# Last layer of a four-layer kernel: output rows scattered by GpSimd to token order instead of gathered

## The chip, the cores and the metric

One core of a Trainium2 chip runs the whole kernel as one program. The metric is the device time of an execution in microseconds (us); the figure for a kernel is the median over its runs.

## The reference, cut to what matters

Four layers, each with attention and a feed-forward part, work on 2048 tokens of 256 numbers. The change lies in the feed-forward part of the last layer, a mixture of 16 experts beside a shared expert. Each token goes to its two best experts:

```
shared  = (silu(x @ sfc1.T) * (x @ sfc2.T)) @ sfc3.T
logits  = x @ gate_w.T
top_w, top_idx = top_k(logits, 2);  top_w = softmax(top_w)
moe[t]  = sum over its two experts e of  top_w * (silu(x[t] @ w1[e].T) @ w2[e].T)
out     = residual + tanh(g) * (moe + shared)
```

## The kernel before, in words

Tokens stand in 16 tiles of 128 (one token per partition); `xn(t)` is tile t of the normalised input XN, `xs(t)` of the residual X. Every engine runs its own list of instructions in order, and all waits are written out by hand on semaphores; a DMA raises its semaphore by 16 when it has landed.

The last layer's experts run so. VectorE works out for each token and choice a slot: all slots of an expert stand together, padded to whole blocks of 128, at most NB3 = 47 blocks. GpSimd scatters the 16 tiles twice (32 indirect DMAs, line 2738) to the DRAM buffer `xb3` at the rows of `f3_SLI`; there is no more than one in flight per semaphore of four. Meanwhile the first half of the shared expert runs (`pe_shared` for c = 0, 1). Then comes the loop over the 47 blocks. Of a block j:

- SP loads 128 rows of `xb3` into one of four buffers `f3_XG` (line 2526), once the turn of block j - 4 is done; in SP's list the load of block j + 4 stands ahead of the store of block j - 2.
- TensorE turns the block (line 2610), ScalarE keeps the turned block (line 2666), TensorE multiplies by the expert's first weights (`up`, through `mm`, line 149), ScalarE takes the sigmoid (line 2676), VectorE multiplies (line 2713), TensorE turns again (`lift`, line 2627), VectorE copies (line 2720), TensorE multiplies by the second weights (`down`, line 149), and ScalarE keeps the output in one of three buffers `f3_Y` (line 2684).
- SP stores the output to the DRAM buffer `yb3` (line 2537). ScalarE waits for the store of three blocks back before it writes a buffer again.

The steps overlap: in one turn of the loop TensorE does `up` of block j, the turn of block j + 2, `lift` of block j - 1 and `down` of block j - 2. A `down` needs the output before the last one kept.

After the loop TensorE waits until all 47 outputs are kept and runs the second half of the shared expert (c = 2, 3). GpSimd, once all stores have landed, gathers the outputs by slot back to the tokens' order into `f3_G` (32 indirect DMAs, line 826); `f3_G` lies where the experts' weights were. VectorE finishes the shared expert's sums (lines 2571, 2573, 2577) and in between adds the two experts' outputs of each tile, weighted, to the residual (`dve_experts`, line 2591, each tile after its gathers); SP stores the result (line 2762).

At the start SP fills `xb0`, `xb1` and `xb3` with zeros (`sp_blank`, line 229), as padding rows must hold something. The helper `settle` makes an engine wait for the end of its own instruction before it goes on. A rotation of that kind stands also where GpSimd works out a token's scale (lines 159, 160, 165, 166). Other lines named below: 2704 is VectorE's cast of the slots; 999 are the scatters of the first layer and 870 a rounding step of VectorE there; 436 a reduction at the start.

Of the kernel before, what the change touches and what calls it, by code (L numbers as in the profile page):

```python
# [6 lines left out]
ALU = mybir.AluOpType  # L7
ACT = mybir.ActivationFunctionType
AX = mybir.AxisListType
F32 = mybir.dt.float32  # L10
# [3 lines left out]
U32 = mybir.dt.uint32  # L14
I8 = mybir.dt.int8

NT = 16
CAP = 538
NB1, NB3 = 23, 47
RXA = 34 * 128  # L20
STAGES = 8
NEG = -1e30
# [30 lines left out]
def settle(e, own, ins):  # L53

    own.n += 1
    ins.then_inc(own.sem, 1)
    e.wait_ge(own.sem, own.n)


def bc(ap, axis, n):  # L60
    v = ap.unsqueeze(axis)
    shape = list(v.shape)
    shape[axis] = n
    return v.broadcast_to(shape)
# [13 lines left out]
def build(nc, d, out):  # L78
    with ExitStack() as ctx:
# [6 lines left out]
        def sem(name):  # L86
            return ctx.enter_context(nc.semaphore(name))
# [3 lines left out]

        dve, act, pool = Own(sem("dve")), Own(sem("act")), Own(sem("pool"))

        def dram(name, rows):
            return nc.dram_tensor(name, [rows, 256], F32, kind="Internal").ap()

        xb0, yb0 = dram("xb0", RXA), dram("yb0", 8 * CAP)
        xb1, yb1 = dram("xb1", NB1 * 128), dram("yb1", NB1 * 128)
        xb3, yb3 = dram("xb3", NB3 * 128), dram("yb3", NB3 * 128)

        def view(off, *dims, mem=arena):
            n = int(np.prod(dims))
            v = mem[:, off:off + n]
            if len(dims) == 1:
                return v
            names = "abcdef"[:len(dims)]
            return v.rearrange(f"p ({' '.join(names)}) -> p {' '.join(names)}",
                               **{k: s for k, s in zip(names, dims)})
# [2 lines left out]
            return view(off, *dims, mem=rounded)  # L111

        X = view(0, NT, 256)
        XN = view(4096, NT, 256)
        oXT, oAW, oW, oR, oC = 8192, 12288, 16384, 32768, 49152
        XT = view(oXT, 2, 2048)
        oS = oC + NCST
        cst = lambda n: view(oC + CST[n][0], CST[n][1])
# [11 lines left out]
        NBD = view(oT + 201, 1)  # L130
# [3 lines left out]
        onb = view(oT + 314, 64).bitcast(BF16)  # L134
        assert oT + 394 <= 53200
        ident, ones = cst("ident"), cst("ones")
        xn = lambda t: XN[:, t, :]
        xs = lambda t: X[:, t, :]

        s_w3, s_fx = sem("w3_in"), sem("x_out")  # L140
# [27 lines left out]
        def dve_norm(e, n, t, src=xs):  # L168
            e.wait_ge(s_rs, n)
            e.tensor_scalar(xn(t), src(t), MV[:, t, 0:1], RS[:, t:t + 1], ALU.subtract, ALU.mult).then_inc(s_xn, 1)  # L170
# [51 lines left out]

        def sp_blank(e):
            e.wait_ge(s_zsrc, 1)
            for buf, rows in ((xb0, RXA), (xb1, NB1 * 128), (xb3, NB3 * 128)):
                bv = buf.rearrange("(a p) n -> p a n", p=128)
                for a in range(0, rows // 128, 16):
                    k = min(16, rows // 128 - a)
                    e.dma_start(bv[:, a:a + k, :], bc(view(z_tile, 256), 1, k)).then_inc(s_zero, 16)

        def act_begin(e):
            e.wait_ge(s_const, 48)
            e.activation(TG, view(oS, 8), ACT.Tanh).then_inc(s_gate, 1)

        def pool_begin(e):
            e.memset(view(z_tile, 256), 0.0).then_inc(s_zsrc, 1)
            e.wait_ge(s_const, 48)
            for t in range(NT):
                pool_rstd(e, t + 1, t)

        def dve_begin(e):
            e.wait_ge(s_const, 48)
            e.tensor_copy(idb, ident)
            e.tensor_copy(onb, ones).then_inc(s_bf, 1)
            for t in range(NT):
                e.wait_ge(s_xin[t // 4], 16)
                dve_stats(e, t)
                if t:
                    dve_norm(e, t, t - 1)
            dve_norm(e, NT, NT - 1)  # L250
            e.wait_ge(s_gate, 1)

        def pe_begin(e):
# [13 lines left out]
        RC = view(oR + 7544, 2, 16)  # L267
        ON = view(oXT, 2, 256)
        OT = view(oXT + 512, 2, 2, 128)
        RST8 = view(oR + 7936, 64)  # L270
        ETS = [view(oR + 8192, 8, 1024), view(oW + 8192, 8, 1024)]
        OT0, RC0 = view(oXT, 2, 2, 512), view(oXT + 2048, 2, 512)
        SXA = view(oR + 8192, 2, 1024)
# [10 lines left out]
        s_vs, s_te, s_ea, s_ed = sem("v_scaled"), sem("e_turned"), sem("e_kept_a"), sem("e_kept_d")  # L284
        s_pv, s_on, s_to, s_ot, s_wo = sem("values"), sem("o_normed"), sem("o_turned"), sem("o_kept"), sem("o_prod")
        s_late, s_rb = sem("late_in"), sem("divisors_spread")

        def weights(L):
            return view(oAW + 2048 * (L % 2), 4, 2, 256)
# [535 lines left out]
        def pool_gather(e, buf, idx, col, dst, s):  # L825
            e.indirect_dma_start(dst, None, buf, bass.IndirectOffsetOnAxis(idx[:, col:col + 1], 0)).then_inc(s_gth[s], 16)  # L826
# [1685 lines left out]
        f3_SLOT, f3_SLI = view(f3_w + 3488, 32), view(f3_w + 3520, 32).bitcast(U32)  # L2512
        f3_S1 = view(f3_w + 3600, 2, 512)
        f3_q = f3_w + 4624
        f3_XG, f3_XGT, f3_H = view(f3_q, 4, 256), view(f3_q + 1024, 3, 2, 128), view(f3_q + 1792, 2, 128)
        f3_HTT, f3_Y, f3_SGM = view(f3_q + 2048, 2, 128), view(f3_q + 2304, 3, 256), view(f3_q + 3072, 2, 128)
        f3_G = view(oW + 4096, 32, 256)
        s_sg, s_hs = sem("shared_gate"), sem("shared_h")
        GTH3 = (224,) * 4 + (96,) * 4
        RIN3, ROUT3 = (320, 304, 0, 0), (416, 384, 208)  # L2520

        def sp_ffn3(e):
            def load(j):
                if j >= 4:
                    e.wait_ge(s_bt, 23 + j - 3)
                e.dma_start(f3_XG[:, j % 4, :], xb3[128 * j:128 * j + 128, :]).then_inc(s_rin[j % 4], 16)

            for s in range(4):
                e.wait_ge(s_gth[s], GTH3[s])
            for j in range(4):  # L2530
                load(j)
            for j in range(NB3 + 2):
                if j + 4 < NB3:
                    load(j + 4)
                if j >= 2:
                    e.wait_ge(s_bo, 23 + j - 1)
                    e.dma_start(yb3[128 * (j - 2):128 * (j - 2) + 128, :], f3_Y[:, (j - 2) % 3, :]).then_inc(
                        s_rout[(j - 2) % 3], 16)

        def pe_shared(e, c):  # L2540
            for f in range(4):
# [44 lines left out]
        def dve_experts(e, t):  # L2586

            e.wait_ge(s_yd, 40 + t + 1)
            for k in range(2):
                e.wait_ge(s_gth[(2 * t + k) % 8], GTH3[(2 * t + k) % 8] + 16 * (t // 4 + 1))  # L2590
                m = e.scalar_tensor_tensor(out=xs(t), in0=f3_G[:, 2 * t + k, :], scalar=f3_W12[:, k, t:t + 1], in1=xs(t),
                                           op0=ALU.mult, op1=ALU.add)
                if k == 0:
                    settle(e, dve, m)
            m.then_inc(s_fx, 1)
# [60 lines left out]
        def act_ffn3(e):  # L2656
            e.wait_ge(s_gx, 3)
            e.activation(f3_GW, f3_GW, ACT.Exp).then_inc(s_ge, 1)
            for c in range(2):
                act_shared(e, c)  # L2660

            def keep(j):
                e.wait_ge(s_bt, 23 + j + 1)
                if j >= 3:
                    e.wait_ge(s_bu, 46 + j - 2)
                e.activation(f3_XGT[:, j % 3, :, :].rearrange("p k n -> p (k n)"), psum[:, j % 2, 0:256],
                             ACT.Copy).then_inc(s_bx, 1)

            keep(0)
            keep(1)  # L2670
            for j in range(NB3 + 2):
                if j < NB3:
                    e.wait_ge(s_bu, 46 + j + 1)
                    if j >= 2:
                        e.wait_ge(s_bh_, 23 + j - 1)
                    e.activation(f3_SGM[:, j % 2, :], psum[:, 2 + j % 2, 0:128], ACT.Sigmoid).then_inc(s_bg, 1)
                if j + 2 < NB3:
                    keep(j + 2)
                if j >= 2:
                    y = j - 2  # L2680
                    e.wait_ge(s_bd, 23 + y + 1)
                    if y >= 3:
                        e.wait_ge(s_rout[y % 3], ROUT3[y % 3] + 16 * (y // 3))
                    e.activation(f3_Y[:, y % 3, :], psum[:, 6 + y % 2, 0:256], ACT.Copy).then_inc(s_bo, 1)
            for c in range(2, 4):
                act_shared(e, c)

        def dve_ffn3(e):
# [40 lines left out]
            for t in range(12, NT):  # L2729
                dve_experts(e, t)  # L2730

        def pool_ffn3(e):
            e.wait_ge(s_slot, 5)
            e.wait_ge(s_xn, 113 + NT)
            for c in range(32):
                if c >= 4:
                    e.wait_ge(s_gth[c % 4], 96 + 16 * (c // 4))
                e.indirect_dma_start(
                    xb3, bass.IndirectOffsetOnAxis(f3_SLI[:, c:c + 1], 0), xn(c % NT), None,
                    bounds_check=NB3 * 128 - 1, oob_is_err=False).then_inc(s_gth[c % 4], 16)  # L2740
            e.wait_ge(s_bu, 46 + NB3)
            e.wait_ge(s_bd, 23 + NB3)
            for s in range(3):
                e.wait_ge(s_rout[s], ROUT3[s] + 16 * len(range(s, NB3, 3)))
            for t in range(NT):
                for k in range(2):
                    n = 2 * t + k - 4
                    if n >= 0:
                        e.wait_ge(s_gth[n % 8], GTH3[n % 8] + 16 * (n // 8 + 1))
                    pool_gather(e, yb3, f3_SLI, NT * k + t, f3_G[:, 2 * t + k, :], (2 * t + k) % 8)  # L2750

        s_out = sem("out")
# [216 lines left out]
```

## Time and profile before

| | us |
|---|---|
| median of 3 runs | 2112.36 |
| lowest and highest | 2111.26 and 2114.41 |
| the profiled execution | 2113.82 |
| its span in the trace | 2111.9 |
| TensorE busy in the span | 1768.2 (84%) |
| VectorE, ScalarE, GpSimd busy | 1150.9, 892.0, 848.7 |

The span is the time from the first to the last recorded instruction. The engines are PE (TensorE; PEld its weight loads), DVE (VectorE), ACT (ScalarE), POOL (GpSimd) and SP, which only issues DMAs (SPq). A name like L2591 is a line of the kernel. "Idle before" with an engine's name behind it says how long an engine stood still before an instruction, and what ended it. The clock of TensorE is given as a share of 2.4 GHz. A DMA's instruction shows its issue; the time to landing is given by itself.

### The profile page before, as it was taken

How to read it: one execution, taken by the hardware profiler on the slowest of the kernel's cores; microseconds unless marked ns; L12 is line 12 of the kernel's file. 1: busy time of each engine (PE TensorE's matmuls, PEld its weight loads, DVE VectorE, ACT ScalarE, POOL GpSimd, SP SyncE). 2: the span in 40 equal slices, each digit the busy share in tenths (PEclk: the TensorE clock that was granted, in tenths of full speed). 3: DMA queues.
4: the chain of work that ended last, by engine and by line, in shares of the span. 5: the costliest groups of instructions: out<-in, count | busy, mean ns of one | idle time of the engine just before them, and what ended most of it. 6: DMA issues, size and time to landing. Idle time of an engine off the chain costs nothing.

```text
span 2111.9 us, 25765 instructions
## 1 busy us (share of the span) xinstructions
PE 1768.2 (84%) x9054; PEld 1083.5 (51%) x9054; DVE 1150.9 (54%) x2207; ACT 892.0 (42%) x1397; POOL 848.7 (40%) x792
## 2 busy tenths in 40 slices
PE   6937999938966988866996887899999989996998
PEld 3426889815744222253553455555455545554664
DVE  4743554365877566651223498555565555545335
ACT  3313443213358877721221455445555345431361
POOL 2170000073487544421002354365665555673305
PEclk9767999968987999987998898799999999998999
DMA  9221332030000000061111100000000000002354
GB/s 370 83 103 59 121 120 77 22 100 1 1 19 1 1 6 6 6 260 50 36 36 59 51 1 1 30 1 0 1 1 0 1 1 0 1 22 88 120 155 129
DMA packets 60987, 113.06 MB, mean 54 GB/s; under 512 B 8229, under 2 KB 51688, under 8 KB 58304
## 3 DMA queue, kind: packets, MB, share of 16 engines
q1 hardware_dynamic: 53184, 90.87, 12.4%
q0 software_dynamic: 7680, 20.57, 3.1%
q8 instruction: 75, 1.23, 0.2%
q14 instruction: 48, 0.39, 0.1%
HBM read 71.18 MB, written 39.80 MB: 53 GB/s over the span
## 4 chain that ended last, share of the span: by engine, by line
PE 68%; DVE 12%; POOL 8%; ACT 5%; issue 5%; DMA 2%; SPq 0%; POOLq 0%; ACTq 0%; DVEq 0%
PE psum L149 64%; POOL arena L1730 3%; DVE arena L2263 2%; POOL arena L826 2%; ACT arena L1520 2%; DVE arena L2327 1%; DVE arena L170 1%; POOL xb L999 1%; POOL arena L1739 1%; DVE arena L2270 1%; DVE arena L154 1%; DMA arena<-xb 1%; PE psum L647 1%; DVE rounded L870 1%; ACT rounded L2164 1%
## 5 line engine op out<-in xcount | busy, mean ns | idle before, releaser
L149 PE MATMUL psum<-arena 128*64 128x512 f32 (+21 forms) x5109 | 1193.6, 462 | 145.3 <-DVE arena L1639 21.2
L149 PEld LDWEIGHTS psum<-arena 128*128 128x128 f32 (+8 forms) x5109 | 566.2, 165 | 655.7 <-issue 433.6
L149 PE MATMUL psum<-rounded 128*128 128x270 f32 (+6 forms) x2688 | 493.0, 337 | 27.6 <-DVE rounded L870 19.6
L149 PEld LDWEIGHTS psum<-rounded 128*128 128x128 f32 (+3 forms) x2688 | 385.0, 190 | 137.1 <-issue 48.0
L2355 POOL TENSOR_TENSOR arena<-arena 128x1024 f32<-128x1024 f32 (+1 forms) x112 | 265.8, 2373 | 135.2 <-ACT arena L2305 133.0
L826 POOL DMA_INDIRECT arena<-yb,arena x80 | 78.1, 976 | 517.5 <-DMA yb<-arena 494.8
L2305 ACT ACTIVATE arena<-psum 128x1024 f32<-128x1024 f32 x144 | 147.4, 1024 | 180.2 <-PE psum L149 179.6
L2263 DVE TENSOR_REDUCE arena<-psum 128x1 f32<-128x512 f32 x256 | 163.5, 682 | 94.9 <-PE psum L149 93.8
L1520 ACT ACTIVATE arena<-psum,arena 128x1024 f32<-128x1024 f32 (+1 forms) x192 | 156.5, 910 | 48.4 <-PE psum L149 48.3
L1746 POOL TENSOR_TENSOR arena<-arena 128x256 f32<-128x256 f32 x128 | 95.5, 770 | 119.2 <-ACT arena L1520 118.5
L1042 ACT ACTIVATE arena<-psum,arena 128x540 f32<-128x540 f32 x64 | 45.5, 711 | 129.3 <-PE psum L149 126.6
L870 DVE SCALAR_TENSOR_TENSOR rounded<-arena,rounded 128x540 fp32r<-128x540 f32 (+1 forms) x96 | 81.8, 884 | 33.4 <-ACT rounded L1048 32.3
L159 POOL TENSOR_SCALAR arena<-arena 128x1 f32<-128x1 f32 x97 | 21.3, 220 | 191.1 <-DVE arena L155 158.5
L2201 DVE SCALAR_TENSOR_TENSOR rounded<-psum,rounded 64x512 fp32r<-64x512 f32 (+1 forms) x80 | 47.6, 595 | 77.0 <-ACT rounded L2179 51.0
L189 PE MATMUL psum<-arena 128*128 128x128 f32 x192 | 30.6, 296 | 54.8 <-DVE arena L170 52.5
L197 ACT ACTIVATE arena<-psum 128x512 f32<-128x512 f32 x48 | 27.3, 596 | 106.5 <-PE psum L189 106.5
L2352 POOL TENSOR_TENSOR arena<-arena 128x1024 f32<-128x1024 f32 x16 | 38.0, 2376 | 82.2 <-ACT arena L2305 82.2
L1106 DVE TENSOR_TENSOR arena<-psum,arena 128x256 f32<-128x256 f32 (+1 forms) x40 | 16.9, 422 | 94.7 <-PE psum L149 94.7
L170 DVE TENSOR_SCALAR arena<-arena 128x256 f32<-128x256 f32 x128 | 62.8, 505 | 6.5 <-POOL arena L160 6.0
L2327 DVE RECIPROCAL arena<-arena 128x128 f32<-128x128 f32 x64 | 58.9, 936 | 7.1 <-ACT arena L2188 6.8
L1652 DVE RECIPROCAL arena<-psum 128x512 f32<-128x512 f32 x16 | 53.7, 3357 | 15.9 <-PE psum L149 15.3
L189 PEld LDWEIGHTS psum<-arena 128*128 128x128 f32 x192 | 23.3, 152 | 70.4 <-DVE arena L170 59.8
(266 smaller groups left out, 1887.5 us busy)
## 6 DMA issues: line engine op xcount, KB each, us to landing
arena<-in_w SPq DMA_DIRECT2D x8, 2048.0 KB, 8.4
yb<-arena SPq DMA_DIRECT2D x102, 128.0 KB
xb<-arena SPq DMA_DIRECT2D x5, 2048.0 KB, 17.7
arena<-xb SPq DMA_DIRECT2D x70, 128.0 KB, 2.2
arena<-in_w1u SPq DMA_DIRECT2D x4, 2048.0 KB, 14.5
arena<-xb SPq DMA_DIRECT2D x8, 512.0 KB
arena<-in_w1d SPq DMA_DIRECT2D x1, 4096.0 KB, 12.1
arena<-in_w3b SPq DMA_DIRECT2D x2, 2048.0 KB, 7.7
```

The lines of the kernel that those rows point to most:

```text
L149: return e.matmul(o, l, r, start=start, stop=stop, skip_group_check=True)
L170: e.tensor_scalar(xn(t), src(t), MV[:, t, 0:1], RS[:, t:t + 1], ALU.subtract, ALU.mult).then_inc(s_xn, 1)
L189: m = e.transpose(pt[:, t, k, :], src(2 * i + t)[:, 128 * k:128 * k + 128], ident)
L826: e.indirect_dma_start(dst, None, buf, bass.IndirectOffsetOnAxis(idx[:, col:col + 1], 0)).then_inc(s_gth[s], 16)
L870: e.scalar_tensor_tensor(out=dst, in0=src, scalar=1.0, in1=hi, op0=ALU.mult, op1=ALU.subtract).then_inc(sig, 1)
L1520: e.activation(PT[:, u % 3, 2 * h:2 * h + 2, 0:n], psum[:, bk:bk + 2, 0:n], ACT.Exp, bias=NBD[:, 0:1]).then_inc(s_ae, 1)
L1730: e.tensor_tensor(RSH[:, t % 4, :], RSH[:, t % 4, :], cst("nhalf")[:, 0:1].broadcast_to([128, 20]), ALU.pow).then_inc(s_rh, 1)
L1746: e.tensor_tensor(PT[:, u % 3, 2 * h:2 * h + 2, 0:128], PT[:, u % 3, 2 * h:2 * h + 2, 0:128], bc(cst("caus"), 1, 2), ALU.mult).then_inc(s_ ...
L2263: m = e.tensor_reduce(x3_MX[:, t, a, c:c + 1], psum[:, bk, :], AX.X, ALU.max)
L2305: e.activation(x3_P[0:rows, g % 4].rearrange("p a n -> p (a n)"), psum[0:rows, bk:bk + 2, :].rearrange("p a n -> p (a n)"), ACT.Exp, scale ...
L2327: e.reciprocal(x3_RC[:, 128 * i:128 * i + 128], x3_SM[:, 128 * i:128 * i + 128]).then_inc(s_rc3, 1)
L2355: m = e.tensor_tensor(ac, ac, x3_P[0:rows, g % 4], ALU.add)
```

## The change

Each token row gets two more numbers at its end, so that rows are 258 numbers long, in XN, in `xb3` and in the four input buffers. They carry the row's place in the tokens' order, 256 t + 2 p + k for tile t, partition p and choice k, less 8192 (GONE). They are written once at the kernel's start; GpSimd adds 1 to them between the scatters of the first and of the second choice (two instructions, at columns 16 and 28). Padding rows hold zeros, so that their place is 8192 after GONE is added back.

In the block loop GpSimd reads the place column of each block, two blocks ahead (`pool_ids3`: wait for the load, add 8192 and convert to an integer, wait for the end, raise `s_ids`), and scatters the 128 kept outputs to the DRAM buffer `yt3`, which is in the tokens' order; places beyond 4095 are dropped. SP no longer stores outputs; its load of block j waits in addition until the place column of block j - 4 is read. ScalarE waits for the scatter of three blocks back. After the loop, when all scatters have landed, SP loads `f3_G` with seven plain DMAs of 1, 1, 2, 2, 2, 4 and 4 tiles; VectorE waits for them where it waited for the gathers. The order of work on TensorE, ScalarE and VectorE is as before.

```diff
+RW, GONE = 258, 8192
...
-        xb3, yb3 = dram("xb3", NB3 * 128), dram("yb3", NB3 * 128)
+        xb3, yt3 = dram("xb3", NB3 * 128, RW), dram("yt3", 2 * 128 * NT)
...
-        XN = view(4096, NT, 256)
-        oXT, oAW, oW, oR, oC = 8192, 12288, 16384, 32768, 49152
+        XN = view(4096, NT, RW)
+        IDS = XN[:, :, 256:258]
+        oXT, oAW, oW, oR, oC = 8224, 12320, 16416, 32800, 49184
...
-        xn = lambda t: XN[:, t, :]
+        xn = lambda t: XN[:, t, 0:256]
...
             dve_norm(e, NT, NT - 1)
+            settle(e, dve, e.tensor_reduce(NBD, cst("tri"), AX.X, ALU.add))
+            settle(e, dve, e.tensor_scalar(NBD, NBD, 2.0, GONE + 2.0, ALU.mult, ALU.add))
+            e.tensor_scalar(IDS, bc(cst("iota")[:, 0:NT], 2, 2), 256.0, NBD, ALU.mult, ALU.subtract)
...
-        RIN3, ROUT3 = (320, 304, 0, 0), (416, 384, 208)
+        RIN3, IDS3 = (320, 304, 0, 0), 0
+
+        BACK3_TILES = {0: 1, 1: 1, 2: 2, 4: 2, 6: 2, 8: 4, 12: 4}
+        BACK3 = dict(zip(BACK3_TILES, list(zip(s_rout, (432, 400, 224))) + list(zip(s_rin, (528, 512, 208, 192)))))
...
                 if j >= 4:
                     e.wait_ge(s_bt, 23 + j - 3)
+                    e.wait_ge(s_ids, IDS3 + j - 3)
                 e.dma_start(f3_XG[:, j % 4, :], xb3[128 * j:128 * j + 128, :]).then_inc(s_rin[j % 4], 16)
...
-            for j in range(NB3 + 2):
-                if j + 4 < NB3:
-                    load(j + 4)
-                if j >= 2:
-                    e.wait_ge(s_bo, 23 + j - 1)
-                    e.dma_start(yb3[128 * (j - 2):128 * (j - 2) + 128, :], f3_Y[:, (j - 2) % 3, :]).then_inc(
-                        s_rout[(j - 2) % 3], 16)
+            for j in range(4, NB3):
+                load(j)
+            e.wait_ge(s_bu, 46 + NB3)
+            e.wait_ge(s_bd, 23 + NB3)
+            for s in range(3):
+                e.wait_ge(s_gth[4 + s], GTH3[4 + s] + 16 * len(range(s, NB3, 3)))
+            for t, (sm, n) in BACK3.items():
+                c = BACK3_TILES[t]
+                e.dma_start(f3_G[:, 2 * t:2 * t + 2 * c, :].rearrange("p (t k) n -> p t (k n)", t=c),
+                            yt3[256 * t:256 * t + 256 * c, :].rearrange("(t p k) n -> p t (k n)", t=c, k=2)).then_inc(sm, 16)
...
             e.wait_ge(s_yd, 40 + t + 1)
+            if t in BACK3:
+                e.wait_ge(*BACK3[t])
             for k in range(2):
-                e.wait_ge(s_gth[(2 * t + k) % 8], GTH3[(2 * t + k) % 8] + 16 * (t // 4 + 1))
...
                     if y >= 3:
-                        e.wait_ge(s_rout[y % 3], ROUT3[y % 3] + 16 * (y // 3))
+                        e.wait_ge(s_gth[4 + y % 3], GTH3[4 + y % 3] + 16 * (y // 3))
...
+        def pool_ids3(e, j):
+            e.wait_ge(s_rin[j % 4], RIN3[j % 4] + 16 * (j // 4 + 1))
+            settle(e, pool, e.tensor_scalar(f3_ID[:, j:j + 1], f3_XG[:, j % 4, 256:257], float(GONE), None, ALU.add))
+            e.sem_inc(s_ids, 1)
+
         def pool_ffn3(e):
...
+                if c in (16, 28):
+                    v = IDS[:, 0:12, :] if c == 16 else IDS[:, 12:16, :]
+                    settle(e, pool, e.tensor_scalar(v, v, 1.0, None, ALU.add))
                 e.indirect_dma_start(
-                    xb3, bass.IndirectOffsetOnAxis(f3_SLI[:, c:c + 1], 0), xn(c % NT), None,
+                    xb3, bass.IndirectOffsetOnAxis(f3_SLI[:, c:c + 1], 0), XN[:, c % NT, :], None,
...
-            for t in range(NT):
-                for k in range(2):
-                    n = 2 * t + k - 4
-                    if n >= 0:
-                        e.wait_ge(s_gth[n % 8], GTH3[n % 8] + 16 * (n // 8 + 1))
-                    pool_gather(e, yb3, f3_SLI, NT * k + t, f3_G[:, 2 * t + k, :], (2 * t + k) % 8)
-
+            for j in range(2):
+                pool_ids3(e, j)
+            for j in range(NB3):
+                if j + 2 < NB3:
+                    pool_ids3(e, j + 2)
+                e.wait_ge(s_bo, 23 + j + 1)
+                e.indirect_dma_start(
+                    yt3, bass.IndirectOffsetOnAxis(f3_ID[:, j:j + 1], 0), f3_Y[:, j % 3, :], None,
+                    bounds_check=2 * 128 * NT - 1, oob_is_err=False).then_inc(s_gth[4 + j % 3], 16)
```

## Rows read from the trace of the kernel before

**Rows 1.** Chain of work that ended last, closing stage: start us, us, what

```profile
2060.90 13.99 PE psum L149 x32
...
2097.49 7.19 PE psum L149 x32
```

**Rows 2.** Timeline of GpSimd, last gather: start us, us, engine, line, operation

```profile
2102.37 1.10 POOL L826 DMA_INDIRECT arena<-yb,arena  x1 [0.30 <-issue]
```

**Rows 3.** DMA issues: operation, count, KB each, median us to landing

```profile
arena<-xb SPq DMA_DIRECT2D x70, 128.0 KB, 2.2
...
arena<-in_w3b SPq DMA_DIRECT2D x2, 2048.0 KB, 7.7
...
xb<-arena POOLq DMA_INDIRECT x80, 2.4
arena<-yb,arena POOLq DMA_INDIRECT x80, 2.8
```

**Rows 4.** Timeline of VectorE, the first expert sums

```profile
2087.05 1.98 DVE L2591 SCALAR_TENSOR_TENSOR arena<-arena 128x256 f32<-128x256 f32 x4
```

**Rows 5.** Busy time by stretch: the block loop (columns in the first line)

```profile
core 0: us, PE busy (x) PEld busy (x) DVE busy (x) ACT busy (x) POOL busy (x), PEclk, DMA share, GB/s
...
1983.00:2060.00 77.00, 69.97 (x419) 50.36 (x419) 23.33 (x94) 45.78 (x140) 0.00 (x0) 1.00 0.50 150
```

**Rows 6.** Timeline of one step of the block loop

```profile
2004.85 0.38 PE L2610 MATMUL psum<-arena 128*128 128x128 f32 x2
...
2005.81 0.38 ACT L2684 ACTIVATE arena<-psum 128x256 f32<-128x256 f32 x1 [0.16 <-PE psum L149]
...
2006.59 0.43 SPq L2526 DMA_DIRECT2D arena<-xb  x1
```

**Rows 7.** Timeline of ScalarE: the first output kept, and the last two

```profile
1987.87 0.38 ACT L2684 ACTIVATE arena<-psum 128x256 f32<-128x256 f32 x1 [0.16 <-PE psum L149]
...
2059.80 0.90 ACT L2684 ACTIVATE arena<-psum 128x256 f32<-128x256 f32 x2 [0.74 <-PE psum L149]
```

**Rows 8.** Waits in the block loop: us in total, times, longest us

```profile
PEld psum L2610 <- DMA arena<-xb: 1.1, 4, 0.4
```

**Rows 9.** Timeline ahead of the token scatters: VectorE's cast, the first scatter

```profile
1935.52 0.18 DVE L2704 CAST arena<-arena 128x32 uint32<-128x32 f32 x1
...
1936.52 1.11 POOL L2738 DMA_INDIRECT xb<-arena  x1 [20.25 <-DVE arena L2704]
```

**Rows 10.** Timeline of GpSimd in an earlier layer: computations between gathers

```profile
437.97 0.95 POOL L826 DMA_INDIRECT arena<-yb,arena  x1 [0.30 <-issue]
438.99 0.20 POOL L165 TENSOR_SCALAR arena<-arena 128x4 f32<-128x4 f32 x1
...
440.58 1.04 POOL L826 DMA_INDIRECT arena<-yb,arena  x1 [0.19 <-issue]
```

**Rows 11.** Timeline: the last token scatter, the first loads, the first two turns

```profile
1976.32 0.97 POOL L2738 DMA_INDIRECT xb<-arena  x1 [0.30 <-issue]
...
1978.81 6.48 SPq L2526 DMA_DIRECT2D arena<-xb  x7
...
1982.31 0.60 PE L2610 MATMUL psum<-arena 128*128 128x128 f32 x4
```

**Rows 12.** Busy time by stretch (columns as in rows 5): two stretches

```profile
80.00:100.00 20.00, 18.83 (x107) 10.42 (x111) 16.80 (x38) 3.59 (x7) 5.62 (x15) 0.91 0.00 1
...
620.00:640.00 20.00, 14.54 (x97) 10.54 (x96) 19.45 (x62) 17.29 (x25) 19.33 (x13) 0.74 0.00 1
```

**Rows 13.** Timeline of VectorE near the start

```profile
44.05 2.35 DVE L436 TENSOR_REDUCE arena<-psum 128x1 f32<-128x1024 f32 x2 [12.81 <-PE psum L149]
```

**Rows 14.** Timelines: indirect DMAs beside work of VectorE, first layer and closing stage

```profile
136.37 4.55 DVE L870 SCALAR_TENSOR_TENSOR rounded<-arena,rounded 128x1024 fp32r<-128x1024 f32 x4
136.44 5.33 POOL L999 DMA_INDIRECT xb<-arena  x1 [0.30 <-issue]
...
2066.96 0.69 DVE L2571 TENSOR_TENSOR arena<-psum,arena 128x512 f32<-128x512 f32 x1 [1.58 <-ACT arena L2565]
2067.12 0.95 POOL L826 DMA_INDIRECT arena<-yb,arena  x1 [0.30 <-issue]
```

More of the change, by code:

```diff
@@ L92, in build, with dram @@
         dve, act, pool = Own(sem("dve")), Own(sem("act")), Own(sem("pool"))
-        def dram(name, rows):
-            return nc.dram_tensor(name, [rows, 256], F32, kind="Internal").ap()
+        def dram(name, rows, n=256):
+            return nc.dram_tensor(name, [rows, n], F32, kind="Internal").ap()
         xb0, yb0 = dram("xb0", RXA), dram("yb0", 8 * CAP)
         xb1, yb1 = dram("xb1", NB1 * 128), dram("yb1", NB1 * 128)
-        xb3, yb3 = dram("xb3", NB3 * 128), dram("yb3", NB3 * 128)
+        xb3, yt3 = dram("xb3", NB3 * 128, RW), dram("yt3", 2 * 128 * NT)
         def view(off, *dims, mem=arena):
@@ L224, in sp_blank @@
             e.wait_ge(s_zsrc, 1)
-            for buf, rows in ((xb0, RXA), (xb1, NB1 * 128), (xb3, NB3 * 128)):
+            for buf, rows, n in ((xb0, RXA, 256), (xb1, NB1 * 128, 256), (xb3, NB3 * 128, RW)):
                 bv = buf.rearrange("(a p) n -> p a n", p=128)
@@ L228, in sp_blank @@
                     k = min(16, rows // 128 - a)
-                    e.dma_start(bv[:, a:a + k, :], bc(view(z_tile, 256), 1, k)).then_inc(s_zero, 16)
+                    e.dma_start(bv[:, a:a + k, :], bc(view(z_tile, n), 1, k)).then_inc(s_zero, 16)
         def act_begin(e):
@@ L235, in pool_begin @@
         def pool_begin(e):
-            e.memset(view(z_tile, 256), 0.0).then_inc(s_zsrc, 1)
+            e.memset(view(z_tile, RW), 0.0).then_inc(s_zsrc, 1)
             e.wait_ge(s_const, 48)
@@ L269, in build @@
         OT = view(oXT + 512, 2, 2, 128)
-        RST8 = view(oR + 7936, 64)
+        RST8 = view(oR + 7944, 64)
         ETS = [view(oR + 8192, 8, 1024), view(oW + 8192, 8, 1024)]
@@ L286, in build @@
         s_late, s_rb = sem("late_in"), sem("divisors_spread")
+        s_ids = sem("rows_ids_read")
         def weights(L):
@@ L2514, in build @@
         f3_q = f3_w + 4624
-        f3_XG, f3_XGT, f3_H = view(f3_q, 4, 256), view(f3_q + 1024, 3, 2, 128), view(f3_q + 1792, 2, 128)
-        f3_HTT, f3_Y, f3_SGM = view(f3_q + 2048, 2, 128), view(f3_q + 2304, 3, 256), view(f3_q + 3072, 2, 128)
+        f3_XG, f3_XGT, f3_H = view(f3_q, 4, RW), view(f3_q + 1032, 3, 2, 128), view(f3_q + 1800, 2, 128)
+        f3_HTT, f3_Y, f3_SGM = view(f3_q + 2056, 2, 128), view(f3_q + 2312, 3, 256), view(f3_q + 3080, 2, 128)
+        f3_ID = view(f3_q + 3336, NB3).bitcast(U32)
         f3_G = view(oW + 4096, 32, 256)
@@ L2737, in pool_ffn3 @@
                     e.wait_ge(s_gth[c % 4], 96 + 16 * (c // 4))
+                if c in (16, 28):
+                    v = IDS[:, 0:12, :] if c == 16 else IDS[:, 12:16, :]
+                    settle(e, pool, e.tensor_scalar(v, v, 1.0, None, ALU.add))
                 e.indirect_dma_start(
-                    xb3, bass.IndirectOffsetOnAxis(f3_SLI[:, c:c + 1], 0), xn(c % NT), None,
+                    xb3, bass.IndirectOffsetOnAxis(f3_SLI[:, c:c + 1], 0), XN[:, c % NT, :], None,
                     bounds_check=NB3 * 128 - 1, oob_is_err=False).then_inc(s_gth[c % 4], 16)
[L2741 to L2744, printed above, removed]
-            for t in range(NT):
-                for k in range(2):
-                    n = 2 * t + k - 4
-                    if n >= 0:
-                        e.wait_ge(s_gth[n % 8], GTH3[n % 8] + 16 * (n // 8 + 1))
-                    pool_gather(e, yb3, f3_SLI, NT * k + t, f3_G[:, 2 * t + k, :], (2 * t + k) % 8)
+            for j in range(2):
[7 more added lines that the diff above has]
+                    bounds_check=2 * 128 * NT - 1, oob_is_err=False).then_inc(s_gth[4 + j % 3], 16)
         s_out = sem("out")
```

## The prediction, made before the change was run

> **What bounds the kernel now.** I read the end first. In the chain of waits [rows 1] the last layer's closing stage runs on TensorE's own matmuls from 2060.90 to 2104.7 us, and only then do VectorE's expert sums end it. The 32 gathers lie beside that: GpSimd's timeline has the last one starting at 2102.37 [rows 2], and a gather lands 2.8 us after its issue [rows 3], so about 2105.2, yet VectorE's first expert sums start at 2087.05 straight behind their own engine's work, with no wait [rows 4], and the chain names no gather. So the gathers that the change removes end no wait. A gain can't come from there unless TensorE's stage itself shrinks, and it is not touched.
>
> Then the block loop before it, since the new scatters go there. GpSimd does nothing in it, TensorE is busy 70.0 of 77 us at granted clock 1.00 (2.4 GHz) [rows 5]. One block [rows 6]: the turn of the block two ahead starts at 2004.85, ScalarE keeps the output of the block two behind at 2005.81 and ends it at 2006.19 (1.34 us after the turn), and SP issues the load of the block four ahead of the loop's at 2006.59. The first output is kept at 1988.25, the last at 2060.70 [rows 7]: 46 steps of 1.575 us. A load lands 2.2 us after its issue [rows 3], and TensorE waits for loads 1.1 us in all [rows 8]: the ring of four input buffers is just long enough.
>
> **The change part by part.** My sum stands against the profiled execution, 2113.8 us (span 2111.9), 1.5 above the median of 2112.4.
>
> *Removed: gathers and output writes by SP.* Worth 0 at the end, as above. SP's lighter queue can save at most the 1.1 us of [rows 8].
>
> *Added: per block on GpSimd a wait for the input, a one-column addition whose end it waits for, a semaphore increment, a wait for the kept output, and an indirect scatter.* This is the step that counts, because these run in order and hold up two things: ScalarE may overwrite an output buffer only when the scatter three blocks back has landed, and SP may load a block only when the id four blocks back was read, which is queued behind the scatter seven blocks back.
> - The scatter takes 1.11 us when it is the first after a wait [rows 9] and 0.97 in a series [rows 11]; a gather right behind a computation takes 1.04 [rows 10]. I take 1.05.
> - From its end to the next addition 0.07, the addition 0.20 [rows 10].
> - The increment has no row on GpSimd; between 0 and 0.1, I take 0.05.
> - A scatter whose wait has only just ended starts late: VectorE's cast ends at 1935.70, the first scatter starts at 1936.52, 0.82 us [rows 9]. In a series this preparation lies beside the scatter before it. Here GpSimd's sequencer stands at the end of the addition, which itself runs behind the scatter, so nothing is prepared ahead. Bounds: 0.19, the start behind a computation that nothing waited for (the last gather of [rows 10]), and 0.82. I take 0.82, since the wait is there in every block.
>
> Sum: 1.05 + 0.07 + 0.20 + 0.05 + 0.82 = 2.19 us a block. That is more than 1.575, so GpSimd becomes the loop's pace. One discount: only 4096 of the 47 x 128 = 6016 rows have a place; the others carry an id outside the bound. No row prices a scatter that drops rows. Between nothing saved and a third of the scatter (0.33), I take 0.05, since each id is still read: 2.14.
>
> The end of the loop: the first scatter starts 0.82 after 1988.25, at 1989.1. Output 46 needs the landing of scatter 43: 1989.1 + 43 x 2.14 = 2081.1, landing 2.4 later [rows 3], 2083.5, and 0.4 to keep the output: 2083.9 against 2060.7. That is **+23.2 us**, and TensorE's closing stage starts so much later.
>
> The ring of loads, taken by itself: from turn to kept output 1.34, to the scatter's start 0.82, scatter 1.05, addition and increment 0.32, SP's and TensorE's waking 0.1 (estimate), landing 2.2: 5.83 us over three blocks, 1.94 a block. It is below 2.14, so it does not add; it is the floor if GpSimd is quicker than I think.
>
> *The token scatters get two additions (at columns 16 and 28).* Each makes the next scatter pay the preparation again: 0.07 + 0.20 + 0.82 in place of 0.30, and 0.08 more for the scatter, so 1.7 us for both. The last one starts at 1976.32 and the loads follow at 1978.81 [rows 11]; 1.7 later a block lands at 1982.7 and the second at 1983.2, where TensorE turned both from 1982.31 on. About **+0.5 us**.
>
> *Rows of 258 instead of 256 numbers.* The scatter prepares one row per index; taken as free (1032 against 1024 bytes). Bounds: nothing, or a second piece per row, which would double 0.97 us over 32 scatters, 31 us. All transfers shown have rows of whole kilobytes, so the nearest value is nothing. The blanking of the buffer is over long before use: the transfer engines are idle from 80 to 100 us [rows 12]. The three VectorE operations at the start lie in its 12.81 us of idle time ahead of 44.05 us [rows 13].
>
> *Added: seven plain loads, 4 MB, at the end.* They wait for the last scatter: 1989.1 + 46 x 2.14 + 2.4 = 2089.9. A 2 MB load lands in 7.7 us [rows 3], so all is there about 2106 and the first tile much sooner; VectorE wants it at 2087.05 + 23.7 = 2110.8. Cost 0. If that cover were gone, the 16 us of loading would stand ahead of the sums. SP's 16 stores of the result come after these seven issues and later than them.
>
> Total: 2113.8 + 23.2 + 0.5 = 2137.5, which against the median of the runs is **2136**.
>
> One rule speaks against putting scatters here. A scatter that began beside four VectorE operations with both inputs in SBUF took 5.33 us instead of 0.97, while these took 4.55; a gather beside an operation that reads PSUM took 0.95 [rows 14]. The loop's two VectorE operations read PSUM, so my sum has no such term. The Trainium skill, page "SBUF — State Buffer", section "SBUF: two separate sides", warns of this as a trap: GpSimd is locked out of the port through which it writes descriptors, and the cure is to issue from another queue. Read broadly it would lengthen every scatter of the loop; the rival below prices that from rows.
>
> **The rivals.**
> 1. *The ring of loads sets the pace, not GpSimd's chain.* For it: dropped rows may make scatters cheap. Against it: the addition's wait. It decides below 1.94 a block: 43 x (1.94 - 1.575) = 15.7, with 0.5 and less the 1.5 to the median about 2128; with scatters a third shorter 1.83 and 2124.
> 2. *VectorE holds up the scatters after all.* One operation per block, 0.25 us (23.3 us over 94 operations [rows 5]), one for one as in [rows 14]: 43 x 0.25 = 11 more, 2147. [...]
> 3. *TensorE's clock falls*, since it idles a quarter of each step. Against it, its granted clock is 1.00 now [rows 5]; for it, a stretch with 14.54 of 20 us busy got 0.74 [rows 12]. The loop would hardly notice (1.34 / 0.74 is 0.5 more on the ring, which stays near 2.14), but the closing stage's first group of 13.99 us would take 13.99 / 0.74 = 18.9, 4.9 more: 2141.
> 4. *Not slower:* GpSimd prepares the scatter while the addition runs, so a block costs it 1.05 + 0.07 + 0.20 + 0.19 = 1.51, under 1.575, and the loads still arrive in time. Decided at 1.575. For it: [rows 10]. Against it: the ring even then takes (5.83 - 0.63) / 3 = 1.73, unless loads land faster. It gives 2112.4 - 1.1 + 0.5, about 2112; a gain would need more than the 1.1 us that the loop waits for loads.
> 5. *A row of 258 is two pieces:* +31 at the scatters, about 2168.
>
> **How the numbers follow.** Forecast (GpSimd's chain, 2.0 to 2.4 a block, so 2130 to 2148) 0.60; ring 0.18; VectorE 0.04; clock 0.06; not slower 0.09; two pieces 0.03. The range 2122 to 2150 holds the first two and most of the clock and VectorE cases, and leaves out the last two. Within 0.2% (4.2 us, what a measurement can tell) come 0.07 from the fourth rival, faster 0.02; the rest is slower.
>
> **What would show it.** In the changed profile: steps of the kept outputs near 2.1 us; on GpSimd scatter, addition, and a gap of some 0.8 us in every block; ScalarE's keep of the output waiting for a transfer; a closing stage of unchanged length; loads landed well ahead of VectorE's sums. I am wrong if the gaps on GpSimd stay at 0.2 to 0.3, or if the steps are set by loads (TensorE's turn waiting in every block while GpSimd idles before its scatter).

## The result, and the profile after

The changed kernel takes **2143.25 us** (median of 6 runs, 2139.94 to 2145.73) against 2112.76 for the one before on the same chip: ratio 1.014, 95% interval 1.0124 to 1.0155, so slower by some 30 us. The forecast was 2136, its range 2122 to 2150. The profiled execution took 2145.68 us, its span is 2143.4 (before 2111.9): 31.5 us to be found.

First GpSimd in the block loop, where before it did nothing [rows 5]. Timeline of the changed kernel, GpSimd alone: start us, us, engine, line, operation, and in brackets the idle time ahead with what ended it (L2773 is the scatter, L2752 the addition):

```profile
1990.10 1.07 POOL L2773 DMA_INDIRECT yt<-arena  x1 [6.77 <-ACT arena L2700]
...
2003.29 1.06 POOL L2773 DMA_INDIRECT yt<-arena  x1 [0.87 <-POOL arena L2752]
2004.38 0.23 POOL L2752 TENSOR_SCALAR arena<-arena 128x1 uint32<-128x1 f32 x1
2005.48 1.05 POOL L2773 DMA_INDIRECT yt<-arena  x1 [0.87 <-POOL arena L2752]
...
2025.54 1.06 POOL L2773 DMA_INDIRECT yt<-arena  x1 [1.17 <-issue]
...
2028.96 1.05 POOL L2773 DMA_INDIRECT yt<-arena  x1 [2.10 <-issue]
...
2087.84 1.05 POOL L2773 DMA_INDIRECT yt<-arena  x1 [0.87 <-ACT arena L2700]
```

Scatter 1.05, 0.04, addition 0.23, and then 0.87 us in which GpSimd stands still behind its own addition: 2.195 us a block, where the outputs came every 1.575 before [rows 7]. From the scatter at 1990.10 to the one at 2087.84 are 43 steps in 97.74 us, 2.27 each; 37 of them are 2.19 to 2.21, the other six 2.49 to 3.42 and together 3.3 us too long.

The answer to [rows 7], timeline of ScalarE, the first and the last three outputs kept:

```profile
1988.93 0.38 ACT L2700 ACTIVATE arena<-psum 128x256 f32<-128x256 f32 x1 [0.31 <-PE psum L151]
...
2086.83 0.38 ACT L2700 ACTIVATE arena<-psum 128x256 f32<-128x256 f32 x1 [0.55 <-DMA yt<-arena]
2087.86 0.38 ACT L2700 ACTIVATE arena<-psum 128x256 f32<-128x256 f32 x1 [0.65 <-DMA yt<-arena]
2090.07 0.38 ACT L2700 ACTIVATE arena<-psum 128x256 f32<-128x256 f32 x1 [1.82 <-DMA yt<-arena]
```

From the first to the last output kept it is 101.14 us (1989.31 to 2090.45), before 72.45. That is 28.7 of the 31.5. The last output waits for the landing of scatter 43, issued at 2087.84.

Yet most waits on the way there look like another cause. Waits of the changed kernel in the loop (us in total, times, longest us), the answer to [rows 8]:

```profile
POOL yt L2773 <- POOL arena L2752: 29.6, 34, 0.9
...
PEld psum L2626 <- DMA arena<-xb: 19.9, 31, 1.7
...
PE psum L2626 <- DMA arena<-xb: 13.5, 27, 1.5
```

TensorE waits for loads (the weight load of the turn 19.9 us, 1.1 before), and ScalarE for landed scatters only three times, in the rows above. Read by itself this says "the loads are the bound". But a load of block j may be issued only after the addition for block j - 4, and that stands in GpSimd's list behind the scatter of block j - 7: a slow GpSimd shows up as late loads. Which of the two sets the pace, waits can't tell; the second experiment does.

The closing stage and its start, chain of waits (start us, us, what), then single rows of the timelines of SP and VectorE and two stretches (columns as in [rows 5]); these answer to [rows 1, 2, 4]:

```profile
2088.16 2.50 issue
2090.66 15.68 PE psum L151 x32
2107.18 20.92 PE psum L151 x64
2128.94 7.19 PE psum L151 x32
```

```profile
2094.89 3.64 SPq L2552 DMA_DIRECT2D arena<-yt  x7
...
2118.50 1.91 DVE L2607 SCALAR_TENSOR_TENSOR arena<-arena 128x256 f32<-128x256 f32 x4
```

```profile
1984.00:1990.00 6.00, 5.71 (x32) 5.29 (x33) 1.77 (x7) 2.91 (x9) 0.00 (x0) 0.72 0.19 50
...
2090.00:2107.00 17.00, 15.67 (x32) 6.59 (x32) 5.41 (x8) 2.77 (x5) 3.02 (x3) 0.90 0.67 224
```

The seven plain loads are issued from 2094.89 on, and the first sums start at 2118.50 without a wait, so they are hidden as the gathers were. But the first group of matmuls takes 15.68 instead of 13.99 us, at a mean granted clock of 0.90, so for a part of it the lower level of 1.2 GHz. The same is seen at the loop's start: 0.72 in 1984 to 1990 us. From the last output kept to the end are 52.95 us, before 51.2: 1.75 more.

Before the loop: the additions between the token scatters, timeline of GpSimd (L2763, L2764), and the first loads; these answer to [rows 9, 11]:

```profile
1935.52 1.10 POOL L2764 DMA_INDIRECT xb<-arena  x1 [20.25 <-DVE arena L2720]
...
1955.81 0.35 POOL L2763 TENSOR_SCALAR arena<-arena 128x24 f32<-128x24 f32 x1
1956.94 1.06 POOL L2764 DMA_INDIRECT xb<-arena  x1 [0.78 <-POOL arena L2763]
...
1977.14 0.98 POOL L2764 DMA_INDIRECT xb<-arena  x1 [0.30 <-issue]
```

```profile
1979.98 5.14 SPq L2538 DMA_DIRECT2D arena<-xb  x7
```

The scatters begin 1.0 us earlier than before in this execution and the last one 0.8 later, so the additions cost 1.8; the first output is kept 1.06 later. The sum: 28.7 + 1.75 + 1.06 = 31.5. Counted from the first scatter, the first output comes 53.79 us later, before 51.73, so the start costs 2.06. The 1.0 between the two figures isn't the change's: in the profiles of the eleven kernels run here the first scatter starts anywhere from 1933.9 to 1936.9 us, with the additions or without.

### The profile page after: what moved, and what is told of

Read it like the earlier page. It is cut to its first block, busy times and chain, and to the rows that moved or that the text cites. A ratio compares the mean times of both kernels' runs of the same rounds, so it can differ in the third digit from the quotient of the medians.

```text
span 2143.4 us, 25904 instructions
## 1 busy us (share of the span) xinstructions
PE 1782.3 (83%) x9054; PEld 1093.0 (51%) x9054; DVE 1154.4 (54%) x2210; ACT 892.9 (42%) x1397; POOL 879.2 (41%) x856
## 4 chain that ended last, share of the span: by engine, by line
PE 63%; DVE 11%; POOL 10%; issue 6%; ACT 6%; DMA 3%; SPq 0%; POOLq 0%; ACTq 0%; DVEq 0%
PE psum L151 60%; POOL arena L1736 3%; DVE arena L2269 2%; POOL arena L832 2%; ACT arena L1526 2%; POOL yt L2773 1%; DMA xb<-arena 1%; DMA arena<-xb 1%; DVE arena L2333 1%; POOL xb L1005 1%; DVE arena L172 1%; POOL arena L1745 1%; DVE arena L2276 1%; PE psum L653 1%; DVE rounded L876 1%
## 5 line engine op out<-in xcount | busy, mean ns | idle before, releaser
L151 PEld LDWEIGHTS psum<-arena 128*128 128x128 f32 (+8 forms) x5109 | 572.5, 166 | 658.7 <-issue 435.0
L832 POOL DMA_INDIRECT arena<-yb,arena x48 | 47.2, 984 | 421.8 <-DMA yb<-arena 408.5
L2773 POOL DMA_INDIRECT yt<-arena x47 | 49.5, 1053 | 49.0 <-POOL arena L2752 29.6
```

The source lines that it names most:

```text
L151: return e.matmul(o, l, r, start=start, stop=stop, skip_group_check=True)
L2773: e.indirect_dma_start(yt3, bass.IndirectOffsetOnAxis(f3_ID[:, j:j + 1], 0), f3_Y[:, j % 3, :], None, bounds_check=2 * 128 * NT - 1, oob_i ...
```

## The experiments

The theory: GpSimd's chain per block (scatter, addition, wait for the addition's end, preparation of the next scatter) paces the loop, and each other part is nearly free. The main rival: the ring of four input buffers.

**1. GpSimd doesn't wait for its own addition.** The scatter waits for a semaphore that the addition raises.

```diff
-            settle(e, pool, e.tensor_scalar(f3_ID[:, j:j + 1], f3_XG[:, j % 4, 256:257], float(GONE), None, ALU.add))
-            e.sem_inc(s_ids, 1)
+            e.tensor_scalar(f3_ID[:, j:j + 1], f3_XG[:, j % 4, 256:257], float(GONE), None, ALU.add).then_inc(s_ids, 1)
...
+                e.wait_ge(s_ids, j + 1)
                 e.wait_ge(s_bo, 23 + j + 1)
```

> GpSimd still reads each block's places, but the addition raises the semaphore itself and GpSimd waits for it only ahead of the scatter of that block, two blocks later. Theory (GpSimd's chain sets the pace, 2.20 us a block, of which 0.87 is the scatter's preparation, exposed because the sequencer stands at the addition's end): the gap ahead of a scatter falls to about 0.2 and the chain to 1.06 + 0.04 + 0.23 + 0.19 = 1.52. Then the ring of loads should take over: 1.34 + 0.82 + 1.06 + 0.32 + 0.1 + 2.0 (the loads now land in 2.0) = 5.64 over three blocks, 1.88 a block, so 43 x 0.32 = 14 us saved: 2129. If the ring plays no part, all 27 us come back: 2116. Rival (the ring was the pace all along): saves under 4 us, 2139 or more.

Measured: 2136.81 us, ratio 1.0108 (1.0084 to 1.0133). That is 6.4 us back, near neither figure of the theory. GpSimd's timeline shows the short chain at the start, and then how it breaks up:

```profile
1989.65 1.07 POOL L2773 DMA_INDIRECT yt<-arena  x1 [6.59 <-ACT arena L2700]
1990.75 0.24 POOL L2752 TENSOR_SCALAR arena<-arena 128x1 uint32<-128x1 f32 x1
1991.16 1.05 POOL L2773 DMA_INDIRECT yt<-arena  x1 [0.17 <-issue]
...
2010.53 1.06 POOL L2773 DMA_INDIRECT yt<-arena  x1 [1.06 <-ACT arena L2700]
2011.63 0.23 POOL L2752 TENSOR_SCALAR arena<-arena 128x1 uint32<-128x1 f32 x1
2012.52 1.05 POOL L2773 DMA_INDIRECT yt<-arena  x1 [0.66 <-POOL arena L2752]
```

The gap falls from 0.87 to 0.17, so the first steps take 1.5 us. Later the outputs come late (TensorE waits 16.8 us for loads), and the 0.6 to 0.8 of preparation comes back wherever GpSimd's queue has stood still: 46 steps take 95.8 us, 2.08 each. A second bound lies close below the first. This run alone can't say whether it is the ring or GpSimd itself.

**2. Eight input buffers instead of four,** with the wait left in. The eight lie where the normalised input XN was, which the loop no longer reads.

```diff
...
-                if j >= 4:
-                    e.wait_ge(s_bt, 23 + j - 3)
-                    e.wait_ge(s_ids, IDS3 + j - 3)
-                e.dma_start(f3_XG[:, j % 4, :], xb3[128 * j:128 * j + 128, :]).then_inc(s_rin[j % 4], 16)
+                if j >= 8:
+                    e.wait_ge(s_bt, 23 + j - 7)
+                    e.wait_ge(s_ids, IDS3 + j - 7)
+                e.dma_start(f3_XG[:, j % 8, :], xb3[128 * j:128 * j + 128, :]).then_inc(s_in8[j % 8], 16)
...
```

> Eight input buffers instead of four, in the place of the normalised input, which is free by then; a load waits for the places of eight blocks back. GpSimd's chain is untouched. Theory (chain): the steps stay 2.20 us; only the slow loads no longer show, 3.3 us in the profile of the changed kernel: 2140. Rival (the ring of loads is the pace): with eight buffers the ring is far too long to bind, and the loop goes back to about 1.6 us a block: 2120 or less.

Measured: 2143.51 us, ratio 1.0143 (1.0117 to 1.0169), the changed kernel's own time. Its waits in the loop:

```profile
ACT arena L2701 <- DMA yt<-arena: 53.2, 35, 3.1
...
POOL yt L2774 <- POOL arena L2753: 32.3, 37, 0.9
```

No wait for loads is left, ScalarE waits for scatters in their place, and the time doesn't move. The late loads of the changed kernel were a symptom. The four long steps that had followed loads of 3.31 and 3.21 us are gone here, 1.8 us in all, but the closing stage is 0.85 longer; the other two long steps, to the 17th and the 18th scatter, stay (2.49 and 3.43).

**3. Both at once.**

> Both edits at once: GpSimd does not wait for the end of its own addition (the scatter's queue entry waits for it on a semaphore), and the loads have eight buffers instead of four. Alone they gave 2136.8 and 2143.5 us. Theory: the changed kernel is held by GpSimd's chain of 2.195 us a block; with the wait gone the chain is 1.51 a block, as the first blocks of the first of these two kernels showed, and what kept that kernel at 2.0 a block was the ring of loads behind it. With eight buffers neither binds, so the loop is TensorE's again at about 1.58 a block: 2113 to 2118 us, GpSimd's gaps of 0.2 to 0.4 in most blocks, and TensorE waiting for loads less than 1 us. Rival: what kept the first kernel at 2.0 was not the loads but GpSimd itself (irregular stalls of its own between addition and scatter); then the time stays at 2130 us or more and ScalarE waits for scatters to land, 20 us or more in all, as TensorE did for loads there.

Measured: 2114.59 us (10 runs), ratio 1.0004 (0.9994 to 1.0014). GpSimd's timeline in the middle of the loop, and the waits of the loop:

```profile
2007.16 1.06 POOL L2774 DMA_INDIRECT yt<-arena  x1 [0.17 <-issue]
2008.26 0.23 POOL L2753 TENSOR_SCALAR arena<-arena 128x1 uint32<-128x1 f32 x1
2008.65 1.05 POOL L2774 DMA_INDIRECT yt<-arena  x1 [0.17 <-issue]
```

```profile
POOL yt L2774 <- ACT arena L2701: 11.2, 10, 6.8
...
ACT arena L2701 <- DMA yt<-arena: 8.7, 14, 1.4
```

The chain is 1.49 us a block, TensorE never waits for a load, and from the first to the last output kept it is 70.5 us, so the loop is TensorE's again. So the second bound of experiment 1 was the ring, and the two edits, worth 6.4 and nothing alone, are worth 28.7 together.

**4. A second addition per block,** the same one done twice.

```diff
+            settle(e, pool, e.tensor_scalar(f3_ID[:, j:j + 1], f3_XG[:, j % 4, 256:257], float(GONE), None, ALU.add))
             settle(e, pool, e.tensor_scalar(f3_ID[:, j:j + 1], f3_XG[:, j % 4, 256:257], float(GONE), None, ALU.add))
```

> The place column of each block is added and waited for twice. Theory (chain): one more addition of 0.23 and the wait for it, about 0.1, stand in GpSimd's order in every block, 0.3 to 0.35 more: 43 x 0.33 = 14 us, 2157. Rival (ring of loads): a third of it a block, 0.11 x 43 = 5 us, 2148.

Measured: 2157.26 us, ratio 1.0217 (1.0195 to 1.0238). Timeline of GpSimd (L2752 and L2753 are the two additions, L2774 the scatter):

```profile
2002.07 0.24 POOL L2752 TENSOR_SCALAR arena<-arena 128x1 uint32<-128x1 f32 x1
2002.38 0.21 POOL L2753 TENSOR_SCALAR arena<-arena 128x1 uint32<-128x1 f32 x1
2003.46 1.07 POOL L2774 DMA_INDIRECT yt<-arena  x1 [0.87 <-POOL arena L2753]
```

Steps are 2.49 us, and the gap is still 0.87: every 0.3 us in that list is paid in each block. GpSimd waits for the end of the first addition too, and there the second starts 0.07 us later. So the wait by itself is cheap; what costs is that a DMA stands behind it.

**5. VectorE reads the places; GpSimd only scatters.** The same instruction, put behind VectorE's copy of the block, raises `s_ids` itself.

```diff
...
                     e.tensor_copy(f3_HTT[:, y % 2, :], psum[:, 4 + y % 2, 0:128]).then_inc(s_ba, 1)
+                if j + 2 < NB3:
+                    dve_ids3(e, j + 2)
...
             for j in range(NB3):
-                if j + 2 < NB3:
-                    pool_ids3(e, j + 2)
+                e.wait_ge(s_ids, j + 1)
                 e.wait_ge(s_bo, 23 + j + 1)
```

> VectorE, which is idle two thirds of the loop, reads the places instead of GpSimd; GpSimd only scatters, and a load no longer stands behind a scatter. Theory (chain): GpSimd needs 1.3 us a block at most, the loop goes back to TensorE's 1.58 and the wide rows alone are left: 2113 to 2115. Rival (scatters under VectorE's work, or their landing, cost time by themselves): the loop stays above 1.8 us a block, 2122 or more.

Measured: 2112.24 us (10 runs), ratio 0.9995 (0.9984 to 1.0007). Timeline of GpSimd:

```profile
2004.98 0.98 POOL L2773 DMA_INDIRECT yt<-arena  x1 [0.77 <-DVE arena L2756]
2006.26 0.98 POOL L2773 DMA_INDIRECT yt<-arena  x1 [0.30 <-issue]
2007.55 0.98 POOL L2773 DMA_INDIRECT yt<-arena  x1 [0.31 <-issue]
```

With four buffers, the whole loss is gone: a scatter with nothing of GpSimd's own between takes 0.98, with 0.30 ahead of it, 1.28 us a block. Two small terms cancel in this total: the start still comes some 2 us later (53.64 from the first token scatter to the first output kept, before 51.73), and the loop takes 70.56 us from the first to the last output, 1.9 less than the 72.45 before (71.9 to 72.8 in three other profiles of the old loop).

**6. Wide rows alone:** the kernel before with rows of 258, the places and the two additions, but its own stores and gathers.

```diff
...
+                if c in (16, 28):
+                    v = IDS[:, 0:12, :] if c == 16 else IDS[:, 12:16, :]
+                    settle(e, pool, e.tensor_scalar(v, v, 1.0, None, ALU.add))
                 e.indirect_dma_start(
-                    xb3, bass.IndirectOffsetOnAxis(f3_SLI[:, c:c + 1], 0), xn(c % NT), None,
+                    xb3, bass.IndirectOffsetOnAxis(f3_SLI[:, c:c + 1], 0), XN[:, c % NT, :], None,
```

> The kernel before with rows of 258 numbers, the places written and the two additions between the token scatters, but with stores and gathers as before. Theory: 0.5 us as predicted for the two additions, up to 2 us if the loop's late start of the changed kernel (1.06 us, and scatters 1.8 us longer) comes from them and from TensorE's lower clock behind the wait: 2113 to 2115. Rival (wide rows themselves cost, as two pieces or slow transfers): 2118 or more.

Measured: 2115.31 us (12 runs), ratio 1.0013 (1.0005 to 1.0022): 1 to 4.6 us, more than the forecast's 0.5. In a series, scatters of wide rows take 0.97 to 0.99, before 0.97 to 0.98, and loads land after 2.2 us as before; the two additions leave the same two gaps of 0.78. From the first token scatter to the first output kept are 53.75 us here, as in the changed kernel (53.79), and 51.73 before; the loop and the closing stage are about as long as before (71.90 and 51.29 us, before 72.45 and 51.20). So it is the late start, 2.0 us, of which the two additions make 1.8. The rows were not tried without the additions.

**7. The kernel before without its gathers** and without VectorE's waits for them. It leaves out the experts' part of the output.

```diff
...
-            for t in range(NT):
-                for k in range(2):
-                    n = 2 * t + k - 4
-                    if n >= 0:
-                        e.wait_ge(s_gth[n % 8], GTH3[n % 8] + 16 * (n // 8 + 1))
-                    pool_gather(e, yb3, f3_SLI, NT * k + t, f3_G[:, 2 * t + k, :], (2 * t + k) % 8)
```

> The kernel before without the 32 gathers and the waits for them; VectorE adds whatever lies in the buffer, so the experts' part of the output is left out. Theory (the gathers end no wait): no change, 2112 to 2113. Rival (the gathers hold up the closing stage): 4 us or more faster.

Measured: 2112.07 us (12 runs), ratio 0.9995 (0.9986 to 1.0004). Taking all 32 gathers away gains nothing that shows.

**8 and 9. Is there a use for the early outputs?** In the kernel before the run ends with a row of expert sums on VectorE behind TensorE's last matmuls. Plain loads bring the outputs earlier than gathers do (in the first of the two runs below they are issued from 2064.4 to 2067.3 and land within 12 us; the last gather of the kernel before is issued at 2102.37), so the sums can go ahead into VectorE's gaps. One order of sums was tried on the kernel of experiment 5 and on the kernel before:

```diff
...
-            dve_shared(e, 2)
             for f in range(4):
+                dve_shared_up(e, 2, f)
+            for t in range(2):
+                dve_experts(e, t)
+            for t in range(8, 12):
+                dve_shared_down(e, t)
+                dve_experts(e, t - 6)
+            for f in range(4):
                 dve_shared_up(e, 3, f)
-                dve_experts(e, 2 * f)
-                dve_experts(e, 2 * f + 1)
-            for t in range(8, 12):
-                dve_shared_down(e, t + 4)
-                dve_experts(e, t)
+                for t in range(6 + 2 * f, min(8 + 2 * f, 13)):
+                    dve_experts(e, t)
             for t in range(12, NT):
-                dve_experts(e, t)
+                dve_shared_down(e, t)
+                if t + 1 < NT:
+                    dve_experts(e, t + 1)
...
```

> Places by VectorE as in the run before, and the expert sums moved ahead: VectorE adds tiles 0 to 11 in its idle time of the closing stage and tiles 12 to 15 before TensorE's last sums instead of after, so that nothing but one addition follows the last matmul. Theory (the end is TensorE's stage plus VectorE's tail of 4.66 us): the tail goes, about 4.5 us less than the run with the old order, so some 2109, below the kernel before. Rival (the sums delay VectorE's part of the shared expert, on which TensorE waits): no gain or a loss.

> The kernel before with the same early order of the sums, still with gathers. Theory: the last gather lands at 2105.2, VectorE's last sums follow it at once: 0.9 for tile 15 and 0.5 for the last addition, so the end comes near 2107 instead of 2109.8, 2.5 to 3 us less: 2110. Rival (gathers land too late for the early order and hold up TensorE): no gain or a loss.

Measured: on the kernel of experiment 5 2108.53 us (12 runs), ratio 0.9981 (0.9972 to 0.9990); on the kernel before 2111.75 us (12 runs), ratio 0.9993 (0.9983 to 1.0004). Timelines of VectorE: the end of the first, then the second:

```profile
2101.84 1.00 DVE L2608 SCALAR_TENSOR_TENSOR arena<-arena 128x256 f32<-128x256 f32 x2
2103.17 0.48 DVE L2592 SCALAR_TENSOR_TENSOR arena<-psum,arena 128x256 f32<-128x256 f32 x1 [0.33 <-PE psum L151]
2103.57 1.00 DVE L2608 SCALAR_TENSOR_TENSOR arena<-arena 128x256 f32<-128x256 f32 x2
2104.89 0.48 DVE L2592 SCALAR_TENSOR_TENSOR arena<-psum,arena 128x256 f32<-128x256 f32 x1 [0.33 <-PE psum L151]
```

```profile
2101.17 0.48 DVE L2592 SCALAR_TENSOR_TENSOR arena<-arena 128x256 f32<-128x256 f32 x1 [0.94 <-DMA arena<-yb,arena]
```

In the first the last operation is the one behind TensorE's last matmul, and nothing follows it; in the second the sums now wait for gathers. So the changed way of bringing the outputs back does have a use of some 4 us against the kernel before (3.2 against the kernel before with the same order), once it costs the loop nothing and the order of VectorE's work is changed with it. That is the fastest of the kernels run.

## Why the prediction came out, and where it missed

- *The gathers are worth nothing at the end:* right (experiment 7), and the seven plain loads were hidden as the sum had it.
- *GpSimd's chain of 2.19 a block is the pace:* right, and in the sum's own parts: scatter 1.05 forecast and 1.05 measured, addition 0.20 and 0.23, 0.07 and 0.04 ahead of it, increment and late preparation 0.87 and 0.87. The value at issue, 0.82 or 0.19 for the preparation, was taken from the first token scatter [rows 9] and not from the gather behind an addition [rows 10]; experiments 1 and 3 show both, depending on whether GpSimd waits. That the gap came out to the hundredth is in part luck: the 0.05 for the increment had no row behind it, and in experiment 6 the gap behind an addition without an increment is 0.78, not 0.82.
- *A discount of 0.05 for rows that are dropped:* wrong. A third of all rows is dropped, and no scatter of the loop behind an addition took less than 1.05, not even those of the last blocks, which moved nothing (rows in the last section). 43 x 0.055 is 2.4 us.
- *Even steps:* wrong by the six long ones, 3.3 us. Four came with slow loads and went with eight buffers; the two to the 17th and 18th scatter came also in experiments 2 and 3 at the same scatters, and in experiment 4, whose list has one more addition a block, to the 13th and the 18th (2.78 and 4.08). The transfer record has two packets of an instruction queue between 2025 and 2027 us in the changed kernel; that GpSimd waited there for its own code was not tried and stays open.
- *The ring of loads doesn't add:* right (experiment 2). As a floor of 1.94 it was mis-sized: in experiment 1 the loop took 2.08 a block. The floor counts one late preparation and a load of 2.2 us for three blocks. On the chain of experiment 1 several scatters in a row had to be prepared late, 0.3 to 0.7 us each, and three loads took 3.0 us and more; the steps to the 17th and 18th scatter took 4.47 and 3.55 us. The first rival's 2128 was therefore too low, and so was my 2129 before experiment 1; 2136.8 was measured.
- *The token scatters' additions, +0.5:* too low. The terms of 1.7 us for both were right (1.8 measured), but the cover was not there: counted from the first token scatter, the first output came 2.0 to 2.1 later in the changed kernel and in experiment 6, and the times of experiment 6 put 1 to 4.6 us on it.
- *A closing stage of unchanged length:* wrong by 1.75 us. It is what the third rival named, a lower clock in the first group of matmuls, at a smaller price than 4.9. Its reason, that TensorE idles in the loop, isn't borne out by the same group in experiments 1, 3 and 5 (chains of waits):

```profile
2084.11 13.98 PE psum L151 x32
...
2061.33 15.68 PE psum L151 x32
...
2059.54 13.98 PE psum L151 x32
```

TensorE waits most in the loop of experiment 1 and has 13.98; experiments 3 and 5 have full loops and differ. Just ahead of the group TensorE stood still for 2.50 us in the changed kernel and 3.09 in experiment 2 (16.56 us for the group), but for 1.19 in experiment 3, where the granted clock of the group was 0.89, and 1.15 in experiment 1, where it was 1.00. What lowers the clock there is open.

- *VectorE doesn't hold up the scatters:* right. The 47 scatters of the loop took 0.98 to 1.07 us beside 94 operations of VectorE, all of which read PSUM. The broad reading of the Trainium skill, page "SBUF — State Buffer", section "SBUF: two separate sides", was too broad: the lock there is for VectorE operations in a two-port mode, or with two inputs in SBUF against a GpSimd instruction that reads SBUF, and those of the loop have one input in SBUF at most. The short scatters agree with that; the operations of [rows 14] have two.

In sum: 2.4 for dropped rows, 3.3 for long steps, 1.75 for the closing stage and 1.5 for the start, less 0.2 for a landing that was a little quicker and 1.0 for token scatters that began earlier, are the 7.8 us by which the profiled run exceeds the forecast of 23.7. That GpSimd's chain is the pace was right; four small terms missed in the same direction.

## What to carry to other kernels

When work is moved to an idle engine, count its whole list per turn of the loop, and the time to prepare a DMA with it: it is hidden while the engine's queue can run ahead, and paid in full when the DMA stands right behind a wait. Two rings that hold each other up look alike in a list of waits; lengthen one and see whether the time moves, and if it doesn't, don't conclude that it is harmless, since it may be the next bound. And a transfer that is hidden anyway is worth nothing until the work behind it is put earlier.

## What was not expected of the hardware

Waiting for the end of an instruction of its own and raising a semaphore costs GpSimd some 0.7 us ahead of an indirect DMA (gap 0.87 against 0.17), three times the addition itself, and 0.07 ahead of another addition (experiment 4). A scatter that directly follows another takes 0.98 us, one behind an addition 1.05. Dropping rows doesn't shorten a scatter: with a third of all rows dropped, every one behind an addition took 1.05 to 1.07 us. What the queue of the indirect DMAs moved in the changed kernel in 2076 to 2080 and in 2084 to 2088 us (packets, MB, share of the DMA engines' time):

```profile
q0 software_dynamic: 96, 0.26, 18.3%
...
q0 software_dynamic: 96, 0.00, 1.6%
```

The second stretch belongs to scatters whose rows are all dropped. They took 1.05 and 1.06 us like the full ones of the first.
